# A DLRM tower: weights loaded behind the tables, ids spread over 128 rows, a gram of 26 by 26, single signals in the last tile

### What is the reference?

```python
e = jnp.stack([tbl_k[ids[:, k]] for k in range(26)], axis=1)      # 512 x 26 x 128, float32
combined = jnp.concatenate([dense[:, None, :], e], axis=1)        # 512 x 27 x 128
inter = jnp.einsum('bfd,bgd->bfg', combined, combined)
flat = inter[:, iu, ju]                                           # pairs f < g: 351
h = jnp.concatenate([dense, flat, dense], axis=1)                 # 512 x 607
h = relu(h @ W_top1 + b_top1)                                     # 607 x 512
h = relu(h @ W_top2 + b_top2)                                     # 512 x 256
y = h @ W_top3                                                    # 256 x 1
```

### Which lines change?

The weights are loaded in seven pieces of 256 KB (W_top1 in five, W_top2 in two) after all ten tables, each released by one more group of one-hots, with four semaphores in place of one; the small parameters go right after the dense features. Table 0 moves from ScalarE's queue to SyncE's, and row ids go ahead of column ids. The ids are spread by a product over 128 rows (ten of ids, the others zero) with one column of the identity broadcast as the stationary operand. The gram leaves out column 0 on one side and row 26 on the other. In the last tile each layer-1 block has its own signal, and its ReLUs alternate between ScalarE and VectorE. The three orders are changed.

```diff
-WEIGHT_LOADS = 5
+WEIGHTS_AFTER = 8
...
 PE_ORDER = """
-    ids0 ids1 dense ids2 turn0 pick0a pick0b turn1 ids3 pick1a turn2 pick1b ids4 turn3 pick2a turn4 pick2b
-    ids5 pick3a turn5 pick3b turn6 ids6 gram0 pick4a gram1 pick4b ids7 turn7 gram2 gram3 turn8 pick5a turn9
-    pick5b gram4 ids8 gram5 cols0 gram6 turn10 gram7 first0 pick6a first1 turn11 first2 pick6b turn12 first3
-    pick7a cols1 pick7b turn13 second0 pick8a turn14 second1 pick8b turn15 third0 gram8 first4 gram9 first5
-    gram10 first6 gram11 first7 turn16 second2 cols2 second3 turn17 third1 turn18 first8 turn19 first9 gram12
-    first10 gram13 first11 gram14 second4 gram15 second5 third2 taildense cols3 tailfirst0 tailfirst1
+    ids0 ids1 dense ids2 pick0a turn0 pick0b turn1 ids3 pick1a turn2 pick1b ids4 pick2a turn3 pick2b turn4
+    ids5 pick3a turn5 pick3b ids6 pick4a turn6 gram0 pick4b ids7 gram1 turn7 gram2 pick5a gram3 pick5b ids8
+    turn8 pick6a turn9 pick6b cols0 gram4 gram5 turn10 gram6 first0 gram7 first1 turn11 first2 pick7a cols1
+    first3 pick7b turn12 second0 second1 pick8a turn13 third0 pick8b first4 turn14 first5 gram8 first6 gram9
+    first7 gram10 turn15 gram11 second2 turn16 second3 cols2 third1 turn17 first8 turn18 first9 first10 turn19
+    first11 gram12 second4 gram13 second5 gram14 third2 gram15 taildense cols3 tailfirst0 tailfirst1
     tailfirst2 second6 second7 third3
 """.split()
 ACT_ORDER = """
-    split0 split1 dense turn0 split2 pick0 turn1 split3 turn2 split4 pick1 split5 turn3 turn4 split6 pick2
-    split7 turn5 pick3 turn6 split8 turn7 split9 pick4 turn8 turn9 pick5 cols0 turn10 first0 turn11 pick6
-    turn12 first1 cols1 pick7 turn13 second0 turn14 second1 pick8 third0 turn15 first2 first3 turn16 second2
-    cols2 second3 turn17 third1 turn18 turn19 first4 first5 second4 second5 third2 cols3 first6 second6 third3
+    split0 split1 dense split2 turn0 pick0 split3 turn1 split4 turn2 pick1 split5 turn3 split6 pick2 turn4
+    split7 turn5 pick3 turn6 pick4 split8 turn7 split9 pick5 turn8 turn9 pick6 cols0 turn10 first0 turn11
+    cols1 first1 pick7 second0 turn12 second1 turn13 third0 pick8 turn14 first2 first3 turn15 second2 turn16
+    second3 cols2 third1 turn17 turn18 first4 turn19 first5 second4 second5 third2 cols3 first6 second6 third3
 """.split()
 DVE_ORDER = """
-    hot0 hot1 rest0 hot2 rest1 hot3 rest2 hot4 rest3 hot5 rest4 hot6 rest5 hot7 rest6 hot8 rest7 hot9 hot10
-    hot11 weights hot12 rest8 fold0 hot13 rest9 hot14 hot15 fold1 hot16 hot17 fold2 fold3 tailfirst tailsecond
+    hot0 rest0 hot1 rest1 hot2 rest2 hot3 hot4 rest3 hot5 rest4 hot6 rest5 hot7 rest6 hot8 rest7 hot9 hot10
+    hot11 hot12 rest8 hot13 fold0 hot14 rest9 hot15 weights hot16 fold1 hot17 fold2 fold3 tailfirst tailsecond
 """.split()
...
         row_ids = sb("row_ids", [P, TILES, TABLES], I32)
         col_ids = sb("col_ids", [NLOADS, BATCH], I32)
-        col_ids_r = sb("col_ids_r", [NLOADS, BATCH], F32R)
-        ident_r = sb("ident_r", [NLOADS, NLOADS, P], F32R)
+        col_ids_r = sb("col_ids_r", [P, BATCH], F32R)
+        ident_r = sb("ident_r", [P, NLOADS], F32R)
         chunk_row = sb("chunk_row", [P, CHUNKS], I32)
         chunk_rows = sb("chunk_rows", [P, CHUNKS], F32)
         dense_sb = sb("dense_sb", [P, TILES, EMB], F32)
...
         @block.sync
         def _(sp):
-            weight_loads = [
-                (w1_sb[:, 0], w1[0:EMB]),
-                (w1_sb[:, 1], w1[EMB + KROWS:]),
-                (w1_sb[:, 2:], w1[EMB:EMB + KROWS].rearrange("(c p) n -> p c n", p=P)),
-                (w2_sb[:], w2.rearrange("(c p) n -> p c n", p=P)),
-                (small_sb[:], small)]
+            w1_rows = [w1[0:EMB], w1[EMB + KROWS:]] + [w1[EMB + c * P:EMB + (c + 1) * P] for c in range(KC)]
+            weight_loads = [(w1_sb[:, n], rows, w1_dense_in if n < 2 else w1_pairs_in) for n, rows in enumerate(w1_rows)]
+            for c in range(0, N1, 2):
+                w2_rows = w2[c * P:(c + 2) * P].rearrange("(c p) n -> p c n", p=P)
+                weight_loads.append((w2_sb[:, c:c + 2], w2_rows, w2_in))
+            sp.dma_start(row_ids[:], ids_rows).then_inc(row_ids_in, 16)
             sp.dma_start(col_ids[:], ids_cols).then_inc(col_ids_in, 16)
-            sp.dma_start(row_ids[:], ids_rows).then_inc(row_ids_in, 16)
-            for x in range(1, NLOADS):
+            for x in range(NLOADS):
                 if x >= TABLE_RING:
                     sp.wait_ge(lo_set, x - TABLE_RING + 1)
                 load_table(sp, x)
                 if x == 1:
                     sp.dma_start(dense_sb[:], dense).then_inc(dense_in, 16)
-                if 3 <= x < 3 + len(weight_loads):
-                    sp.dma_start(*weight_loads[x - 3]).then_inc(weights_in, 16)
+                    sp.dma_start(small_sb[:], small).then_inc(small_in, 16)
+
+            for n, (dst, src, loaded) in enumerate(weight_loads):
+                sp.wait_ge(hot_set, WEIGHTS_AFTER + n)
+                sp.dma_start(dst, src).then_inc(loaded, 16)
             sp.wait_ge(y_out, TILES)
             sp.dma_start(out, y_sb[:]).then_inc(out_stored, 16)
...
                     pe.wait_ge(hot_set, HALVES * (j - 1))
                 job_tables, c0 = JOBS[j]
                 for n, name in enumerate(job_tables):
-                    mm = pe.matmul(ids_ps[j % 2][:, n * JOB_COLS:(n + 1) * JOB_COLS], ident_r[:, LOADS.index(name)],
+                    x = LOADS.index(name)
+                    mm = pe.matmul(ids_ps[j % 2][:, n * JOB_COLS:(n + 1) * JOB_COLS],
+                                   ident_r[:, x:x + 1].to_broadcast([P, P]),
                                    col_ids_r[:, c0:c0 + JOB_COLS], start=True, stop=True)
                 mm.then_inc(ids_spread, 1)
...
                     else:
                         pe.wait_ge(folded, t * NFOLDS)
                 for g in range(quarter * GROUPS // 4, (quarter + 1) * GROUPS // 4):
-                    at = g % GRAM_HALF * FEATS
+                    at = g % GRAM_HALF * TABLES
                     for q in range(QUADS):
                         b = t * P + q * GROUPS + g
-                        mm = pe.matmul(gram_ps[q * SLOTS:q * SLOTS + FEATS, half, at:at + FEATS],
-                                       embT[:, b], embT[:, b], start=True, stop=True, tile_position=(0, q * SLOTS))
+                        mm = pe.matmul(gram_ps[q * SLOTS:q * SLOTS + TABLES, half, at:at + TABLES],
+                                       embT[:, b, 0:TABLES], embT[:, b, 1:FEATS], start=True, stop=True, tile_position=(0, q * SLOTS))
                 if quarter == 3:
                     mm.then_inc(gram_done, 1)
...
                 if block_of == 0:
                     if t == 0:
                         pe.wait_ge(w1_dense_set, 1)
+                        pe.wait_ge(w1_pairs_in, 16 * KC)
                         pe.wait_ge(picked_out, len(EARLY))
                     else:
                         pe.wait_ge(layer2_out[1], t)
...
                     pe.wait_ge(cols_out, t + 1)
                 for c in range(KC):
                     mm = pe.matmul(dst, w1_sb[:, 2 + c, at], pairsT[:, c], start=False, stop=(c == KC - 1))
-                if block_of % 2 == 1:
-                    mm.then_inc(layer1_done, 1)
+                mm.then_inc(layer1_done, 1)
             def tail_dense():
                 pe.wait_ge(layer2_out[1], TAIL)
...
                 for n in range(N1):
                     mm = pe.matmul(layer1_bank(TAIL, n), w1_sb[:, 2 + c, n * P:(n + 1) * P], pairsT[:, c],
                                    start=False, stop=(c == KC - 1))
-                    if c == KC - 1 and n % 2 == 1:
+                    if c == KC - 1:
                         mm.then_inc(layer1_done, 1)
             def cols(t):
...
             def layer2(k):
                 t, block_of = k // N2, k % N2
+                if k == 0:
+                    pe.wait_ge(w2_in, 16 * N1 // 2)
                 for c in range(N1):
-                    if block_of == 0 and c % 2 == 0:
-                        pe.wait_ge(layer1_out[c // 2], t + 1)
+                    if block_of == 0:
+                        pe.wait_ge(layer1_out[c % 2], t * N1 // 2 + c // 2 + 1)
+                    if block_of == 0 and c == 0 and t < TAIL:
+
+                        pe.wait_ge(layer1_out[1], t * N1 // 2 + 1)
                     mm = pe.matmul(layer2_bank(t, block_of)[:, 0:P], w2_sb[:, c, block_of * P:(block_of + 1) * P],
                                    h1[:, c], start=(c == 0), stop=(c == N1 - 1))
                 mm.then_inc(layer2_done, 1)
             def layer3(t):
-                pe.wait_ge(layer2_out[0], t + 1)
-                pe.wait_ge(layer2_out[1], t + 1)
                 for c in range(N2):
+                    pe.wait_ge(layer2_out[c], t + 1)
                     mm = pe.matmul(mlp_ps[0][:, 0:1], h2[:, c], w3[:, c:c + 1], start=(c == 0), stop=(c == N2 - 1))
                 mm.then_inc(y_done, 1)
...
         @block.scalar
         def _(act):
```

(41 more changed lines are left out.)

### What did one profiled run look like?

How to read it: one execution, slowest core, us unless ns; L and a number is a source line. 1 busy time by engine, 2 the same in 40 slices (tenths; PEclk the granted TensorE clock), 3 DMA queues, 4 the chain that set the end, 5 groups by cost and what they waited for, 6 DMA issues and landing times.

```text
span 123.7 us, 3645 instructions
## 1 busy us (share of the span) xinstructions
PE 94.3 (76%) x1622; PEld 86.1 (70%) x1622; DVE 71.6 (58%) x119; ACT 51.5 (42%) x74; POOL 68.9 (56%) x74
## 2 busy tenths in 40 slices
PE   0334996480399869996995999999899879697971
PEld 0222985470398768975984998999789779585861
DVE  6599999769924999999998619600004200024030
ACT  3535347284037625078243056173721664212220
POOL 2277777887877878788888787878784000000000
PEclk9999999998559999999999999999999999999997
DMA  3952689789995764121212121212221000000000
GB/s 125 248 110 53 211 222 270 162 264 293 243 241 136 204 170 122 45 62 33 64 27 64 48 64 42 68 44 62 49 60 54 0 0 5 5 5 0 5 0 1
DMA packets 5928, 12.00 MB, mean 97 GB/s; under 512 B 1900, under 2 KB 2924, under 8 KB 5912
## 3 DMA queue, kind: packets, MB, share of 16 engines
q1 hardware_dynamic: 3582, 6.79, 21.0%
q0 software_dynamic: 2176, 4.46, 13.9%
q10 hardware_dynamic: 154, 0.51, 1.3%
HBM read 11.75 MB, written 0.00 MB: 95 GB/s over the span
## 4 chain that ended last, share of the span: by engine, by line
PE 54%; POOL 13%; issue 11%; DMA 9%; ACT 6%; DVE 5%; SPq 0%; ACTq 0%
POOL emb L282 13%; PE pick_ps L339 10%; PE pick_ps L344 9%; PE gram_ps L363 8%; PE mlp_ps L423 6%; PE mlp_ps L383 6%; DMA emb<-tbl,row_ids 6%; PE turn_ps L302 4%; DVE one_hot L529 4%; DMA row_ids<-ids_rows 3%; PE mlp_ps L379 3%; ACT table_hi L452 2%; ACT embT L465 2%; PE mlp_ps L431 2%; PE mlp_ps L399 1%
## 5 line engine op out<-in xcount | busy, mean ns | idle before, releaser
L282 POOL DMA_INDIRECT emb<-tbl,row_ids x68 | 68.3, 1005 | 24.5 <-issue 20.1
L529 DVE TENSOR_SCALAR one_hot<-ids_ps,chunk_rows 125x512 fp32r<-125x512 f32 x72 | 48.5, 739 | 5.1 <-PE pick_ps L344 3.6
L444 ACT COPY embT<-turn_ps 128x512 f32<-128x512 f32 (+1 forms) x20 | 21.1, 1053 | 18.3 <-PE turn_ps L302 18.3
L557 DVE STREAM_TRANSPOSE pairs<-gram_ps 128x128 f32<-128x128 f32 (+1 forms) x28 | 8.7, 312 | 30.1 <-PE gram_ps L363 29.2
L339 PE MATMUL pick_ps<-one_hot,table_hi 125*128 125x256 f32 x112 | 20.9, 313 | 1.3 <-ACT embT L465 1.3
L302 PE MATMUL turn_ps<-ident,emb 128*128 128x128 f32 x68 | 12.1, 296 | 9.9 <-DMA emb<-tbl,row_ids 9.4
L344 PE MATMUL pick_ps<-one_hot,table_lo 125*128 125x256 f32 x112 | 19.1, 296 | 0.0
L339 PEld LDWEIGHTS pick_ps<-one_hot,table_hi 125*128 125x128 f32 x112 | 17.0, 210 | 1.9 <-ACT embT L465 1.7
L344 PEld LDWEIGHTS pick_ps<-one_hot,table_lo 125*128 125x128 f32 x112 | 16.7, 207 | 0.0
L302 PEld LDWEIGHTS turn_ps<-ident,emb 128*128 128x128 f32 x68 | 8.1, 149 | 11.2 <-DMA emb<-tbl,row_ids 10.3
L535 DVE TENSOR_TENSOR table_lo<-table,table_hi 125x1024 fp32r<-125x1024 f32 x10 | 12.2, 1216 | 6.0 <-ACT table_hi L452 6.0
(11 more groups left out here) (54 smaller groups left out, 65.2 us busy)
## 6 DMA issues: line engine op xcount, KB each, us to landing
table<-tbl SPq DMA_DIRECT2D x9, 448.0 KB
emb<-tbl,row_ids POOLq DMA_INDIRECT x68, 2.7
w_sb<-w SPq DMA_DIRECT2D x1, 768.0 KB, 8.2
w_sb<-w SPq DMA_DIRECT2D x2, 256.0 KB, 4.3
w_sb<-w SPq DMA_DIRECT2D x1, 512.0 KB, 8.7
table<-tbl SPq DMA_DIRECT2D x9, 52.0 KB
table<-tbl ACTq DMA_DIRECT2D x1, 448.0 KB
dense_sb<-dense SPq DMA_DIRECT2D x1, 256.0 KB, 5.6
```

The source lines that it names most:

```text
L282: pool.indirect_dma_start(emb[:, x % EMB_RING, f - f0], None, tables[f - 1], bass.IndirectOffsetOnAxis(ap=row_ids[:, t, f - 1:f], axis=0)) ...
L444: nc.scalar.copy(embT[:, t * P:(t + 1) * P, f0:f1].rearrange("p b f -> p f b"), turn_ps[:, 0:(f1 - f0) * P].rearrange("p (f b) -> p f b", ...
L529: last = nc.vector.tensor_scalar(one_hot[0:PR, k % HOT_RING, c], ids_ps[j % 2][0:PR], chunk_rows[0:PR, at:at + 1], None, ALU.is_equal)
```

### How fast was the old version?

| | value |
|---|---|
| time, median of 3 | 124.32 us |
| profiled execution: time, span | 125.4 us, 123.7 us |
| granted TensorE clock, mean | 0.965 |
| TensorE matmul busy | 94.3 us (76%) |
| VectorE busy | 71.6 us (58%) |
| GpSimd busy | 68.9 us (56%) |
| ScalarE busy | 51.5 us (42%) |
| DMA moved | 12.00 MB, mean 97 GB/s |
| a gather's median time from issue to landing | 2.7 us |
| VectorE's weight sum | 0.68 us |

### What was expected?

VectorE's one-hot chain, then TensorE, were taken to bound: 58 us from 5 us, plus 53.0 us, ends at 116 us, less 0.5 to 1. With a 114 us gather floor: span near 115.5, plus 0.6; predicted 116, range 113 to 120 us.

### Did it help?

The kernel now needs 5.5% less time.

The changed kernel takes 116.75 us (median of 4, 116.49 to 118.01), against 124.95 us before (median of 4): a ratio of 0.945, with a 95% interval of 0.931 to 0.959. The profiled execution took 116.52 us; its span is 114.7 us instead of 123.7, 9.0 us less, and its mean granted TensorE clock is 1.0 instead of 0.965.

A forecast was written before the change was run, and what follows sets the result against it.

The forecast's parts named there:

- The forecast of 116 us and of a clear gain: Whole kernel: 116 us, range 113 to 120 us; faster given 0.86, within 2% 0.10, slower 0.04.
- The step that the weights behind all tables take away most of VectorE's 6.0 us of waiting: First half: moving 1.8 MB of weights behind all tables removes most of VectorE's 6.0 us waiting for tables' upper parts.
- VectorE's work up to the weight sum: First half: 16 one-hot groups, ten subtractions, folds and the sum take 58 us from about 5 us, ending at 63 us.
- TensorE reaches layer 1 some 3 us early: Start of layer 1: TensorE arrives some 3 us ahead of VectorE's weight sum and idles there.
- The rest from the first matmul of layer 1 to the end: Layer 1 to end: 56.2 us before, 53.0 us with job 6's picks ahead and one gram quarter behind; end at 116 us.
- gram and tail: Late part: the 26 by 26 gram and the tail's single signals take off another 0.5 to 1 us.
- The floor by the gathers: GpSimd's 68 gathers put the last turn at 93 to 94 us; 22.0 us less two 0.9 us blocks follow: 114 us.
- The wide product: Spreading of the ids on TensorE: as many columns as before, so no gain or cost was given.
- The 0.6 us put on top of the span: Whole kernel: the time was set 0.6 us above a span of near 115.5 us.

### Why the time fell, and where the prediction was right or wrong

The main cause: the first stage was held up by late arrivals. Tables and gathered rows landed late beside 1.8 MB of weights, the row ids landed 4.0 us after their issue instead of 1.8, and the order made ScalarE's casts of tables wait behind copies of gathered rows. The first stage ends with the turn of tile 0's pairs on TensorE. Put for equal work (the new order has two picks, 3.9 us, ahead of this turn and two gram quarters, 1.3 us, behind it), it moved from 63.4 + 2.6 = 66.0 us to 59.0 us: 7.0 of the 9.0 us of span. VectorE's wait for the upper parts of the tables went from 6.0 to 0.1 us, TensorE's for gathers from 9.4 us to none that is listed. Of the other 2.0 us, 1.0 us lies between the folds of the last tile and the turn of its pairs, and 0.7 us between that turn and the last copy of the result (7.1 us before, 6.4 us after).

The granted clock goes with these waits and does not give the gain by itself. In the kernel before it fell to 0.50 while TensorE idled 5.5 us for a gather, and the next pick took 3.1 us instead of 1.9. But with the weights and the head of the queue changed, an execution at a mean clock of 1.0 took 120.94 us, and three at 0.971 took 119.5 to 120.4 us.

No single part did this. The weights behind the tables alone gave 122.2 us, the orders alone 122.2 us, each some 3 us better than the kernel before beside them (125.3 us), at ratios of 0.976 and 0.974 against 0.945 for the whole change. With everything but the weights' move the kernel took 119.4 us, with everything but the orders 118.9 us, with everything but the new head of the queue (row ids first, table 0 on SyncE) 117.1 us, against 116.75 us for all. These were timed apart from the changed kernel, and by their ratios to the kernel before (0.947, 0.950 and 0.956 against 0.945) none differs clearly from it; that the parts matter there is seen in the traces, whose spans are 118.2, 116.3 and 115.5 us against 114.7. The head shows that shares are not fixed prices: in the old order, with the weights behind the tables, it took TensorE's waits for gathers from 7.0 to 1.4 us and brought the end of the first stage 1.7 us sooner, while in the new order only 2.1 us of waiting came back without it. What it is worth is not settled by the times.

Point by point:

- The forecast of 116 us and of a clear gain was right. VectorE's wait does go, and the weights do lie in its way.
- The step that the weights behind all tables take away most of VectorE's 6.0 us of waiting, and that the time follows, was right in its first half only. Alone they cut the wait from 6.0 to 1.7 us and the time by 3 us, less than half of the gain. The row that named the table's upper part had ScalarE as its releaser; the forecast read it as the shared queue and did not follow it one step back, to the copies of turns that ScalarE ran first and to the gathers these waited for. The new orders and the earlier row ids got no share in removing the waits, and the orders, put in alone, gained as much as the weights.
- VectorE's work up to the weight sum, 58 us from 5 us on, ends at 63 us in the forecast, and at 61.1 us in the trace: it began at 4.6 us, and back to back a group of one-hots cost 2.64 us, not 2.72, and a subtraction 1.13 us, not 1.2.
- That TensorE reaches layer 1 some 3 us early and idles there for VectorE's sum was wrong. The weight sum was done at 61.1 us, and layer 1 began at 63.8 us; TensorE was the later of the two, since from 40.3 us on the chain is TensorE's. That the start came within 0.8 us of the forecast 63 us, by another path, was luck.
- The rest from the first matmul of layer 1 to the end, 53.0 us and up to 1 us less for gram and tail, was mis-sized: it took 114.7 - 63.8 = 50.9 us. In the last tile, from the start of the pairs' folds to the turn of the pairs it is 2.4 us instead of 3.4, and from there to the end 9.0 instead of 9.8 (rows below). The first is the third layer of tile 2, now done ahead of the last gram quarter, and had no term in the sum: with the new orders alone it is 2.45 us, with all but the orders 3.1 us. The second is the single signals: with the new orders alone it stays 9.8 us, with all but the orders it is 8.8 us. The smaller gram brought next to nothing: a quarter's row took 0.66 us instead of 0.67.
- The floor by the gathers, 93 to 94 us for the last turn of gathered rows, did not bind. Its terms (a start at 5.5 us, 68 gathers of 1.3 us, 2.7 us of landing) add up to 96.6 us, and the start was too late: the row ids landed in 1.8 us instead of 4.0, the last gather was issued by 88.8 us, and the turn at 96.8 us waited for TensorE.
- The wide product was rightly given nothing: 367 ns with 128 rows, 374 ns with 10. Its weight load took 231 ns instead of 226. The Trainium skill (TensorE: Matmul & The Clock Gate, section LDWEIGHTS) says that a load of 32 rows takes as long as one of 128; the trace agrees for 10.
- The 0.6 us put on top of the span to get the time was too little: the two profiled executions show 1.7 us (125.4 against 123.7) and 1.8 us (116.52 against 114.7). A span forecast 0.8 us too long, 115.5 instead of 114.7, covered for it; that the time came so close was luck in this part.

The folds of the last tile and the turn of its pairs, the kernel before and then the changed one (start us, us, engine and line):

```profile
110.49 2.39 DVE L557 STREAM_TRANSPOSE pairs<-gram_ps 128x96 f32<-128x96 f32 x7 [13.69 <-PE gram_ps L363]
...
113.92 0.27 PE L413 MATMUL turn_ps<-ident,pairs 128*128 128x128 f32 x1
```

```profile
103.31 2.36 DVE L571 STREAM_TRANSPOSE pairs<-gram_ps 128x64 f32<-128x64 f32 x7 [13.29 <-PE gram_ps L371]
...
105.73 0.33 PE L421 MATMUL turn_ps<-ident,pairs 128*128 128x128 f32 x1 [1.37 <-DVE pairs L571]
```

### What carries over to other kernels?

A wait row names the last releaser; go back from it along that engine's own order until a transfer or the longest chain is met, before one part of a change is given the whole gain. Bulk loads that are wanted late belong behind the transfers that an early stage waits for, and an engine that serves two streams should take first the one that the bottleneck waits for. Where several parts relieve the same stage, take each one out and put each one in alone: the two differ.

### What did the runs show of the hardware?

Gathers on GpSimd's queue are slowed by loads on another engine's queue. Of those issued in the first 50 us the median landing was 4.6 us with the weights between the tables, 3.2 us with the weights moved alone, and with the weights put back into the changed kernel:

```profile
DMA to landing us min/median/max: 2.5/4.7/7.6
```

In the changed kernel itself it was 3.5 us. Over all 68 gathers the pages give 2.7 us before and 3.2 us after: the weights are now issued from 38 to 52 us, beside gathers that TensorE never waits for. The Trainium skill (DMA: Bandwidth & Descriptors, section Queues, rings and completion order) says that each DMA engine goes round the queues that have work for it, packet by packet. The longer landings fit this; the turns of the engines themselves are not seen in these traces.

The granted clock fell to the lower of its two levels, 1.2 of 2.4 GHz, not only after long idling, as in the kernel before (5.53 us), but also after short. TensorE's instructions in the changed kernel with the old head, four matmuls to a row:

```profile
37.85 0.74 PE L352 MATMUL mlp_ps<-one_hot,table_lo 125*128 125x256 f32 x4 [1.16 <-DVE table_lo L549]
...
40.49 0.71 PE L321 MATMUL ids_ps<-col_ids_r,ident_r 128*128 128x256 f32 x2 [0.95 <-DVE one_hot L543]
41.00 1.05 PE L347 MATMUL pick_ps<-one_hot,table_hi 125*128 125x256 f32 x4
41.85 1.05 PE L352 MATMUL pick_ps<-one_hot,table_lo 125*128 125x256 f32 x4
...
46.17 0.64 PE L352 MATMUL pick_ps<-one_hot,table_lo 125*128 125x256 f32 x4
46.65 0.64 PE L347 MATMUL pick_ps<-one_hot,table_hi 125*128 125x256 f32 x4
```

TensorE had idled 1.16 and 0.95 us shortly before; from 41 us on four pick matmuls came every 0.85 us, later every 0.48 us, and the granted clock between 42 and 44 us was 0.50. The changed kernel idled as long at the same place, and its profiled execution kept the full clock; another of its executions had a mean clock of 0.984 and took 118.01 us.
